# An attention and feed-forward kernel: own order of work at the end of the program, and the last batch's odd norms on VectorE

## The chip, the cores and the metric

The kernel runs on one core of a Trainium2 chip. The metric is device time in microseconds for one launch. The engines named below are TensorE (PE, with its weight loads PEld), VectorE (DVE), ScalarE (ACT), GpSimd (POOL) and SyncE (SP, which only issues transfers here). Matrix products go to PSUM, which has eight banks of 128 x 512 float32; everything else lives in SBUF.

## The reference

For each of 8 batches of 256 rows of 256 features: a layer norm, multi-head attention (16 heads of 64, one shared key and value head, one extra null key, a bias per head, causal and padding masks), an output projection with a layer norm behind it, and then a feed-forward block with dequantised weights. Cut to what matters:

```python
xn = layernorm(x, g_in)
q = (xn @ Wq).reshape(b, n, H, DH).transpose(0, 2, 1, 3) * scale
sim = jnp.einsum('bhid,bjd->bhij', q, k) + bias          # masked
attn = jax.nn.softmax(sim, axis=-1)
out = jnp.einsum('bhij,bjd->bhid', attn, v)
out = out.transpose(0, 2, 1, 3).reshape(b, n, INNER) @ Wo
a = layernorm(out, g_out)
h = (a - mu) * jax.lax.rsqrt(var + EPS) * ln_gamma + ln_beta
y = jax.nn.silu(h @ w1 + fc1_bias)
z = y @ w2 + fc2_bias
result = x + a + 0.5 * z
```

## The kernel before

Batches are numbered 0 to 7 (B is 8), heads are taken in pairs, p = 0 to 7, and two pairs make a couple. Every product is made of three float32r matmuls (`three`, L1100 to L1102: high by high, low by high, high by low), so each left and right side is split into a high part (on ACT) and a low part (on DVE or POOL).

One pair of heads passes the engines like this. PE makes the scores in the banks S_ps0 and S_ps1 (L1197). DVE adds the bias row from `score` and takes the minimum (`shift`, L927). ACT takes the exponential with its sum (L643), DVE the reciprocal of the sums (`denominators`, L935). Then the even head is normalised on ACT (`normalise_even`, L652) and the odd head on POOL (`normalise_odd`, L514); only in batch 0 is the odd head normalised on DVE (L942). PE transposes both (`transposes`, L1212, six transposes in T_ps), ACT (L662) and DVE (L951) copy them out as pT, and for each couple PE multiplies them with the values (`values`, L1231, in O_ps); ACT (`o_high`, L672) and DVE (`o_low`, L957) split the result. POOL also prepares the bias rows of the next pair (`bias_scores`, L475), takes every inverse square root (`power`, L479), and makes y_l (`y_low`, L505) and the rows that are added at the end (`base_rows`, L497 and L500).

The other work of a batch consists of jobs, which PE runs between the pairs in the banks G_ps0 to G_ps2: X (transposes of the normalised input), KV, Q (four), W (the output projection, two jobs of 8 head pairs, one for each half of the rows), HT (transposes of the twice normalised rows `hn`, L1120), F1 (first layer, four jobs of 12 matmuls) and F2 (second layer, two jobs of 24 matmuls). A table written by hand (`STEADY`, `SPECIAL`) says at which pair and side each job stands, how many batches it lags, and in which bank it lands; all engines read that one table. Work of several batches overlaps: while batch b attends, the feed-forward of batches b-1 and b-2 is done. Each engine takes its instructions strictly in its own order and waits on semaphores.

Batch number 8 in the table has no attention. It finishes pair 7 of batch 7 (`last_pairs`), and does W, HT, F1 and F2 of batch 7 and F2 of batch 6. Between the W jobs and HT lies a chain that PE waits for: statistics of both W banks (L863, L856, L858), inverse root on POOL, norm (L876), the factor g_out (L880), statistics again (L885), inverse root on POOL, norm (L894). The kernel fills two places there with dummy transposes (`STAY_WARM`, 14 and 14).

Below, T(p) means the six transposes of pair p, V(q) the `values` of couple q, o(q) its split.

Of the kernel before, what the change touches and what calls it, by code (L numbers as in the profile page):

```python
# [73 lines left out]
    B: [(2, "A", "W", 0, 1, 1), (3, "A", "W", 1, 1, 2), (3, "B", "F2", 0, 2, 0), (4, "B", "F2", 1, 2, 1),  # L74
        (5, "A", "HT", 0, 1, 0), (PAIRS, "A", "F1", 0, 1, 2), (PAIRS, "A", "F1", 1, 1, 1),
        (PAIRS, "A", "F1", 2, 1, 0), (PAIRS, "A", "F1", 3, 1, 2), (PAIRS, "A", "F2", 0, 1, 1),
        (PAIRS, "A", "F2", 1, 1, 0)],
# [6 lines left out]

STAY_WARM = (14, 14)
# [45 lines left out]
def build(nc, x, bias_rows, mask_rows, wq, wkv, wo, q1, s1, q2, s2, columns, rows, out):  # L131
    with ExitStack() as ctx:
# [78 lines left out]
        G_ps = [psum(f"G_ps{i}", [P, 512]) for i in range(G_BANKS)]  # L211
# [76 lines left out]

        def last_bank(t):

            return [job[5] for job in timetable(B) if job[2:5] == ("F2", t, B - 1)][0]
# [13 lines left out]
        def steps(b):  # L305

            return range(2, PAIRS) if isinstance(b, int) and b == B else range(PAIRS)

        def pair_runs(b, p):

            return not isinstance(b, int) or 0 <= PAIRS * b + p < PAIRS * B

# [125 lines left out]
        def _(pool):  # L438
# [89 lines left out]
            def batch(b):  # L528
# [14 lines left out]
                for p in range(PAIRS):  # L543
# [27 lines left out]
                    if attends(b) and not (isinstance(b, int) and b == 0):  # L571
                        normalise_odd(b, p)
# [15 lines left out]
        def _(act):  # L588
# [106 lines left out]
            def batch(b):  # L695
# [57 lines left out]
                if isinstance(b, int) and b == B:  # L753
                    last_feed_forward()

            def last_pairs():

                o_high(B, -2)
                even_transposed(B, -1)
                hidden(3, B - 2)  # L760
                o_high(B, -1)
                hidden_high(3, B - 2)
# [13 lines left out]
        def _(dve):  # L776
# [213 lines left out]
            def batch(b):  # L990
# [23 lines left out]
                for p in steps(b):  # L1014
# [32 lines left out]
                    if attends(b):  # L1047
                        denominators(b, p)
                        if isinstance(b, int) and b == 0:
                            normalise_odd(b, p)  # L1050
# [10 lines left out]
                if isinstance(b, int) and b == B:  # L1061
                    last_feed_forward()

            def last_pairs():

                o_low(B, -2)
                odd_transposed(B, -1)
                low("F1", 3, B - 2, bank_of("F1", 3, B - 1))
                hidden_value(3, B - 2)
                o_low(B, -1)  # L1070

# [23 lines left out]
        def _(pe):  # L1095
# [8 lines left out]
            def job(kind, j, c, g_bank, b, tiles=None):  # L1104
                bank = G_ps[g_bank]
                before = bank_before(kind, j, c, b)
                if before and not (tiles and 0 not in tiles):

                    pe.wait_ge(emptied[before[0]], before[1])
                if kind == "X":  # L1110
# [29 lines left out]
                elif kind == "W":  # L1140
# [3 lines left out]
                    for p in range(PAIRS):  # L1144
                        if p == 0:

                            pe.wait_ge(o_split, COUPLES * (c + 1) - 1)
                        if p == PAIRS - 2:
# [92 lines left out]
            def batch(b):  # L1241
                if isinstance(b, int) and b == -1:
# [9 lines left out]
                    return  # L1252
                for p in range(PAIRS):
                    if attends(b):
                        scores(b, p)
# [3 lines left out]
                    if isinstance(b, int) and b == B and p == 0:  # L1259


                        job("F2", 0, B - 2, bank_of("F2", 0, B), B, range(FM - 4))
                    if isinstance(b, int) and b == B and p == 5:
                        warm_up(STAY_WARM[0])
                    for n in jobs_a(b, p):
                        job(*n, b, rest(n, b))
                    if pair_runs(b, p - 1):
                        transposes(b, p - 1)
                    for n in jobs_b(b, p):
                        job(*n, b, rest(n, b))  # L1270
                    if p % 2 == 1 and pair_runs(b, p - 2):
                        values(b, p // 2 - 1)
                    if isinstance(b, int) and b == B and p == 0:
                        job("F2", 0, B - 2, bank_of("F2", 0, B), B, range(FM - 4, FM - 2))
                if isinstance(b, int) and b == B:
                    warm_up(STAY_WARM[1])
                    last_feed_forward()

            def rest(job_, b):

                return range(FM - 2, FM) if isinstance(b, int) and b == B and job_[:2] == ("F2", 0) else None
# [47 lines left out]
```

## Time and profile before

| | |
|---|---|
| median of 3 runs | 430.92 us (430.62, 430.92, 433.46) |
| the profiled execution's own time | 433.36 us |
| its span, first to last instruction | 431.6 us |
| mean granted TensorE clock | 0.972 |
| PE busy | 389.5 us |
| DVE busy | 306.4 us |
| ACT busy | 286.9 us |
| POOL busy | 333.8 us |

The profiled execution has 1.76 us outside its span, and its own time lies at the upper end of the three runs. Its rows give durations and waits; times are counted from the start of its span. In a row of the time line the first number is the start, the second the length, and the brackets hold the idle time of the engine ahead of it and what ended that. Records of matmuls overlap, so their spacing and not their length is what each costs.

### The profile page before, as it was taken

The page shows a single profiled execution, that of the slowest core. Times are in us where ns is not written, and L with a number is a line of the kernel's source. Part 1 is how long each engine was busy: PE and PEld are TensorE (multiplying, and loading weights), DVE is VectorE, ACT ScalarE, POOL GpSimd, SP SyncE. Part 2 cuts the span into 40 slices and gives each one's busy share as a digit, 9 for nine tenths or more (in the row PEclk, how much of TensorE's full clock was granted, in tenths as well). Part 3 has the DMA queues.
Part 4 walks back from the last instruction along what each step waited for, and adds up shares of the span by engine and source line. Part 5 has one row for each costly group of instructions (what it writes and reads, how often), then busy time and mean ns, then how long its engine had stood idle before and what let it go on. Part 6 is the DMA issues. An engine that isn't in the chain of part 4 may idle for free.

```text
span 431.6 us, 11210 instructions
## 1 busy us (share of the span) xinstructions
PE 389.5 (90%) x3500; PEld 347.9 (81%) x3500; DVE 306.4 (71%) x1050; ACT 286.9 (66%) x871; POOL 333.8 (77%) x401
## 2 busy tenths in 40 slices
PE   5576896969999999999899998999899999888995
PEld 5575875958889987989799987999798979767995
DVE  4477997676885788567876788487876786566554
ACT  2385797667684788568874878487766785577122
POOL 4259837788996799769996899769987899588243
PEclk9669998998999999999999999999999999989999
DMA  7653230100000110010000100010000000000000
GB/s 230 228 220 109 99 123 18 36 2 2 28 3 2 50 27 0 0 28 21 27 0 12 36 27 0 0 49 16 11 0 12 12 27 2 14 12 26 2 25 26
DMA packets 12764, 16.86 MB, mean 39 GB/s; under 512 B 2368, under 2 KB 10816, under 8 KB 12608
## 3 DMA queue, kind: packets, MB, share of 16 engines
q1 hardware_dynamic: 11872, 14.59, 10.5%
q10 hardware_dynamic: 864, 1.92, 1.3%
q8 instruction: 15, 0.25, 0.2%
q14 instruction: 13, 0.11, 0.1%
HBM read 14.41 MB, written 2.10 MB: 38 GB/s over the span
## 4 chain that ended last, share of the span: by engine, by line
PE 55%; POOL 15%; DVE 9%; issue 8%; ACT 1%; POOLq 1%; DVEq 0%; ACTq 0%
PE G_ps L1100 11%; PE G_ps L1102 10%; PE G_ps L1101 10%; PE O_ps L1231 8%; PE S_ps L1197 8%; PE T_ps L1212 6%; POOL score L514 5%; POOL score L475 3%; POOL y_l L505 2%; POOL x_rs L479 1%; DVE score L927 1%; DVE pT L951 1%; DVE o_l L957 1%; DVE scratch L827 1%; DVE x_st L900 1%
## 5 line engine op out<-in xcount | busy, mean ns | idle before, releaser
L643 ACT ACTIVATE score<-score,neg_max 128x129 f32<-128x129 f32 (+1 forms) x256 | 113.4, 446 | 19.6 <-DVE neg_max L927 19.2
L475 POOL TENSOR_TENSOR score<-maskrow,bias 128x386 f32<-128x386 f32 x128 | 120.9, 966 | 3.0 <-PE T_ps L1212 1.3
L514 POOL TENSOR_SCALAR score<-score,rdenom 128x128 f32<-128x128 f32 x112 | 91.9, 831 | 21.1 <-DVE rdenom L935 20.1
L927 DVE CUSTOM_DVE_ANT_0 score<-S_ps,score 128x129 f32<-128x129 f32 (+1 forms) x256 | 76.4, 354 | 41.0 <-PE S_ps L1197 22.4
L652 ACT ACTIVATE score<-score,rdenom 128x128 f32<-128x128 f32 (+1 forms) x128 | 51.1, 448 | 34.6 <-DVE rdenom L935 34.6
L1212 PE MATMUL T_ps<-ident,score 128*128 128x128 f32 x384 | 54.4, 279 | 18.2 <-POOL score L514 13.9
L1212 PEld LDWEIGHTS T_ps<-ident,score 128*128 128x128 f32 x384 | 43.3, 143 | 23.0 <-issue 21.8
L1231 PE MATMUL O_ps<-pT,v_live 128*64 128x256 f32 (+1 forms) x512 | 51.9, 348 | 0.0
L643 ACT ACTIVATION_READ_ACCUMULATOR score<-score,neg_max 128x1 f32 x256 | 48.2, 188 | 0.0
L1197 PE MATMUL S_ps<-k_h,q_h 64*128 64x130 f32 (+1 forms) x256 | 43.4, 335 | 4.3 <-DVE neg_max L927 2.2
L1231 PEld LDWEIGHTS O_ps<-pT,v_live 128*64 128x64 f32 x512 | 33.5, 143 | 15.6 <-issue 5.7
L662 ACT ACTIVATE pT<-T_ps 128x384 f32<-128x384 f32 x64 | 30.6, 477 | 20.5 <-PE T_ps L1212 20.4
L1100 PE MATMUL G_ps<-xT_h,wq_h 128*128 128x256 f32 x128 | 40.1, 313 | 3.3 <-DVE k_l L1006 3.0
L1100 PE MATMUL G_ps<-w_h,y_h 128*128 128x256 f32 x128 | 37.5, 293 | 2.1 <-POOL y_l L505 2.1
L1100 PE MATMUL G_ps<-hT_h,w_h 128*128 128x256 f32 x128 | 38.9, 304 | 0.0
L505 POOL TENSOR_TENSOR y_l<-scratch,y_h 128x512 fp32r<-128x512 f32 x28 | 35.9, 1284 | 3.8 <-ACT y_h L636 3.8
L951 DVE COPY pT<-T_ps 128x384 f32<-128x384 f32 x64 | 35.3, 552 | 3.0 <-PE T_ps L1212 2.8
L1100 PE MATMUL G_ps<-wo_h,o_h 128*128 128x256 f32 x128 | 37.4, 292 | 0.0
L1101 PE MATMUL G_ps<-xT_l,wq_h 128*128 128x256 f32 x128 | 37.2, 290 | 0.0
L1197 PEld LDWEIGHTS S_ps<-k_h,q_h 64*128 64x128 f32 x256 | 25.0, 192 | 14.9 <-issue 7.7
L1102 PE MATMUL G_ps<-xT_h,wq_l 128*128 128x256 f32 x128 | 37.1, 290 | 0.0
L1197 PE MATMUL S_ps<-k_l,q_h 64*128 64x130 f32 (+1 forms) x256 | 36.7, 282 | 0.0
(113 smaller groups left out, 1140.6 us busy)
## 6 DMA issues: line engine op xcount, KB each, us to landing
xs<-in_x SPq DMA_DIRECT2D x8, 256.0 KB, 2.9
scratch<-in_q SPq DMA_DIRECT2D x4, 512.0 KB, 3.5
scratch<-in_s SPq DMA_DIRECT2D x4, 512.0 KB, 4.8
scratch<-in_x SPq DMA_DIRECT2D x8, 256.0 KB, 2.8
out_rows<-out_sb SPq DMA_DIRECT2D x16, 128.0 KB, 1.7
bias<-in_bias_rows SPq DMA_DIRECT2D x1, 1544.0 KB, 7.4
scratch<-in_wq SPq DMA_DIRECT2D x2, 512.0 KB, 10.9
scratch<-in_wo SPq DMA_DIRECT2D x2, 512.0 KB, 3.5
```

Source lines behind the costliest of these rows:

```text
L475: g.tensor_tensor(score[:, h % RING, :], maskrow[:, :], bias[:, h, :], ALU.subtract).then_inc(score_bias, 1)
L505: g.tensor_tensor(y_l[:, 2 * j:2 * j + 2, :], t_slot(j, c), view(y_h[:, 2 * j:2 * j + 2, :]), ALU.subtract).then_inc(y_split, 1)
L514: i = g.tensor_scalar(score[:, s, c:c + w], score[:, s, c:c + w], rdenom[:, s, qt:qt + 1], None, ALU.mult)
L643: a.activation(score[:, s, c:c + w], score[:, s, c:c + w], ACT.Exp, bias=neg_max[:, s, qt:qt + 1], scale=-1.0, accum_out=denom[:, s, qt:qt ...
L652: i = a.activation(score[:, s, c:c + w], score[:, s, c:c + w], ACT.Copy, scale=rdenom[:, s, qt:qt + 1])
L927: v.tensor_tensor_reduce(out=score[:, s, c:c + w], in0=S_ps[i][:, s0:s0 + w], in1=score[:, s, c:c + w], scale=1.0, scalar=3.0e38, op0=ALU. ...
L1100: mm(dst, lhs_h, rhs_h, start=first, stop=False)
L1101: mm(dst, lhs_h, rhs_l, start=False, stop=False)
L1102: return mm(dst, lhs_l, rhs_h, start=False, stop=last)
L1197: last = mm(S_ps[i][:, s0:s0 + w], q[r, p, cols], k[r, 0:w], start=n == 0, stop=n == 2)
L1212: last = nc.tensor.transpose(T_ps[i][:, c * P:(c + 1) * P], score[:, s, a:a + P], ident[:, :])
L1231: last = mm(O_ps[DH * i:DH * (i + 1), pair * N + kt * P:(pair + 1) * N], v_live[:, kt, :], pT[:, slot + i, kt * N:N + kt * P], start=kt == ...
```

## The change

1. Batch 7's odd heads are normalised on DVE as in batch 0 (`dve_normalises`), right behind the reciprocals, and no longer on POOL.
2. PE's part of batch 8 is written out on its own (`last_projections`): T(7), four of eight head pairs of W 0, V(3), the rest of both W jobs in pieces, then F2 of batch 6, with HT before its last 12 matmuls. The W jobs land in the score banks S_ps0 and S_ps1, which are free by then (banks 3 and 4 of the table), and so do the last two F1 jobs.
3. The 14 + 14 dummy transposes (`STAY_WARM`) are gone.
4. DVE's chain behind the W jobs is written out (`last_norms`), in another order, and the two sums of F2 of batch 6 stand on either side of the low part of HT. In `last_pairs` the F1 value of job 3 is taken first on DVE, and `hidden_high` comes before `o_high` on ACT.

```diff
-    B: [(2, "A", "W", 0, 1, 1), (3, "A", "W", 1, 1, 2), (3, "B", "F2", 0, 2, 0), (4, "B", "F2", 1, 2, 1),
-        (5, "A", "HT", 0, 1, 0), (PAIRS, "A", "F1", 0, 1, 2), (PAIRS, "A", "F1", 1, 1, 1),
-        (PAIRS, "A", "F1", 2, 1, 0), (PAIRS, "A", "F1", 3, 1, 2), (PAIRS, "A", "F2", 0, 1, 1),
-        (PAIRS, "A", "F2", 1, 1, 0)],
+    B: [(0, "A", "W", 0, 1, 3), (0, "A", "W", 1, 1, 4), (0, "A", "F2", 0, 2, 1), (0, "A", "F2", 1, 2, 0),
+        (0, "A", "HT", 0, 1, 2), (PAIRS, "A", "F1", 0, 1, 1), (PAIRS, "A", "F1", 1, 1, 0),
+        (PAIRS, "A", "F1", 2, 1, 3), (PAIRS, "A", "F1", 3, 1, 4), (PAIRS, "A", "F2", 0, 1, 2),
+        (PAIRS, "A", "F2", 1, 1, 1)],
...
-STAY_WARM = (14, 14)
...
-        G_ps = [psum(f"G_ps{i}", [P, 512]) for i in range(G_BANKS)]
+        G_ps = [psum(f"G_ps{i}", [P, 512]) for i in range(G_BANKS)] + S_ps
...
+        def dve_normalises(b):
+
+            return isinstance(b, int) and b in (0, B - 1)
...
-                    if attends(b) and not (isinstance(b, int) and b == 0):
+                    if attends(b) and not dve_normalises(b):
                         normalise_odd(b, p)
...
                 hidden(3, B - 2)
+                hidden_high(3, B - 2)
                 o_high(B, -1)
-                hidden_high(3, B - 2)
...
                         denominators(b, p)
-                        if isinstance(b, int) and b == 0:
+                        if dve_normalises(b):
                             normalise_odd(b, p)
...
+                low("F1", 3, B - 2, bank_of("F1", 3, B - 1))
                 o_low(B, -2)
                 odd_transposed(B, -1)
-                low("F1", 3, B - 2, bank_of("F1", 3, B - 1))
                 hidden_value(3, B - 2)
                 o_low(B, -1)
+
+            def last_norms():
+
+                attention_stats(0, B - 1, G_ps[bank_of("W", 0, B)])
+                attention_norm(0, B)
+                h_statistics(0, B)
+                attention_stats(1, B - 1, G_ps[bank_of("W", 1, B)])
+                h_norm(0, B)
+                attention_norm(1, B)
+                h_statistics(1, B)
+                h_norm(1, B)
+                low("F2", 0, B - 2, first_bank(0))
+                low("HT", 0, B - 1, bank_of("HT", 0, B))
+                low("F2", 1, B - 2, first_bank(1))
...
+                elif g_bank >= G_BANKS:
+
+                    pe.wait_ge(shifted, 4 * PAIRS * B)
...
-                    for p in range(PAIRS):
-                        if p == 0:
+                    for p in tiles or range(PAIRS):
+                        if tiles:
+                            pe.wait_ge(o_split, COUPLES * c + p // 2 + 1)
+                        elif p == 0:
...
+            def last_projections():
+
+                def rows(t, lo, hi):
+                    job("W", t, B - 1, bank_of("W", t, B), B, range(lo, hi))
+
+                def f2(t, lo, hi):
+                    job("F2", t, B - 2, first_bank(t), B, range(lo, hi))
+
+                transposes(B, -1)
+                rows(0, 0, 4)
+                values(B, -1)
+                rows(0, 4, 6)
+                rows(1, 0, 4)
+                rows(0, 6, 8)
+                rows(1, 4, 6)
+                rows(1, 6, 8)
+                f2(0, 0, FM)
+                f2(1, 0, FM // 2)
+                job("HT", 0, B - 1, bank_of("HT", 0, B), B)
+                f2(1, FM // 2, FM)
```

How this moves the instructions, at three places. First, PE behind V(2) of batch 7, before (w2, y are F2's, T_ps the transposes, O_ps the values; dots stand where rows that repeat are left out):

```order
L1100 MATMUL G_ps0<-w2_h,y_h 128x256
L1101 MATMUL G_ps0<-w2_l,y_h 128x256
L1102 MATMUL G_ps0<-w2_h,y_l 128x256
...
L1212 MATMUL T_ps0<-ident,score 128x128 x3
L1212 MATMUL T_ps1<-ident,score 128x128 x3
L1100 MATMUL G_ps0<-w2_h,y_h 128x256
...
L1231 MATMUL O_ps<-pT,v_live 64x256 x2
...
L1100 MATMUL G_ps1<-wo_h,o_h 128x256
```

and now:

```order
L1239 MATMUL T_ps0<-ident,score 128x128 x3
L1239 MATMUL T_ps1<-ident,score 128x128 x3
L1122 MATMUL S_ps0<-wo_h,o_h 128x256
L1123 MATMUL S_ps0<-wo_l,o_h 128x256
L1124 MATMUL S_ps0<-wo_h,o_l 128x256
...
L1258 MATMUL O_ps<-pT,v_live 64x256 x2
...
L1122 MATMUL S_ps0<-wo_h,o_h 128x256
L1123 MATMUL S_ps0<-wo_l,o_h 128x256
```

T(7) now stands first, with 12 matmuls of W between it and V(3) where 6 of F2 stood. Second, DVE in pair 4 of batch 7, between the statistics of h and the scores of the next pair, before:

```order
L858 TENSOR_SCALAR h_var<-h_mv 128x1
L951 COPY pT<-T_ps1 128x384
L935 RECIPROCAL rdenom<-denom 128x4
L894 TENSOR_SCALAR scratch<-scratch,h_mv,h_rs 128x256 x2
L927 ISA score,neg_max<-S_ps0,score 128x129
```

and now:

```order
L865 TENSOR_SCALAR h_var<-h_mv 128x1
L958 COPY pT<-T_ps1 128x384
L942 RECIPROCAL rdenom<-denom 128x4
L949 TENSOR_SCALAR score<-score,rdenom 128x128
L949 TENSOR_SCALAR score<-score,rdenom 128x256
L901 TENSOR_SCALAR scratch<-scratch,h_mv,h_rs 128x256 x2
L934 ISA score,neg_max<-S_ps0,score 128x129
```

The two pieces of the odd norm stand ahead of the two norms of h that HT waits for. Third, DVE's chain at the end, as it is now:

```order
L892 BN_STATS h_st<-scratch 128x6
L863 BN_AGGR h_mv<-h_st 128x2
L865 TENSOR_SCALAR h_var<-h_mv 128x1
L870 BN_STATS a_st<-S_ps1 128x6
L863 BN_AGGR a_mv<-a_st 128x2
L865 TENSOR_SCALAR a_var<-a_mv 128x1
L901 TENSOR_SCALAR scratch<-scratch,h_mv,h_rs 128x256
L883 TENSOR_SCALAR scratch<-S_ps1,a_mv,a_rs 128x256
```

The first half's statistics of h now stand ahead of the second half's statistics of W, where before they stood behind them, and the sum for F2 no longer stands inside the chain.

## Rows read from the trace of the kernel before

**Rows 1.** The page, part 1: busy us, share of the span, instructions.
```profile
PE 389.5 (90%) x3500; PEld 347.9 (81%) x3500; DVE 306.4 (71%) x1050; ACT 286.9 (66%) x871; POOL 333.8 (77%) x401
```

**Rows 2.** Time line of PE: start, length, what it is, [idle before it, what ended that].
```profile
355.18 0.85 PE L1212 MATMUL T_ps<-ident,score 128*128 128x128 f32 x6 [0.24 <-POOL score L514]
...
379.21 0.63 PE L1120 MATMUL G_ps<-ident,scratch 128*128 128x128 f32 x4 [2.27 <-DVE scratch L894]
380.26 1.52 PE L1212 MATMUL T_ps<-ident,score 128*128 128x128 f32 x6 [0.42 <-POOL score L514]
...
397.81 0.84 PE L1212 MATMUL T_ps<-ident,score 128*128 128x128 f32 x6 [0.66 <-POOL score L514]
...
399.85 1.52 PE L1231 MATMUL O_ps<-pT,v_live 128*64 128x256 f32 x16
...
412.66 0.63 PE L1120 MATMUL G_ps<-ident,scratch 128*128 128x128 f32 x4 [0.38 <-DVE scratch L894]
...
414.79 0.36 PE L1100 MATMUL G_ps<-hT_h,w_h 128*128 128x256 f32 x1
```

**Rows 3.** Time line of DVE, the chain between the W jobs and HT.
```profile
404.44 0.43 DVE L863 BATCH_NORM_STATS2 a_st<-G_ps 128x6 f32<-128x256 f32 x1 [1.54 <-PE G_ps L1102]
...
406.07 0.55 DVE L876 TENSOR_SCALAR scratch<-G_ps,a_mv,a_rs 128x256 f32<-128x256 f32 x1 [0.69 <-POOL a_rs L479]
...
407.26 0.43 DVE L863 BATCH_NORM_STATS2 a_st<-G_ps 128x6 f32<-128x256 f32 x1 [0.19 <-PE G_ps L1102]
...
412.10 0.41 DVE L894 TENSOR_SCALAR scratch<-scratch,h_mv,h_rs 128x256 f32<-128x256 f32 x1 [0.44 <-POOL h_rs L479]
```

**Rows 4.** Time line of DVE, pair 4 of batch 7.
```profile
378.18 0.17 DVE L935 RECIPROCAL rdenom<-denom 128x4 f32<-128x4 f32 x1
378.27 0.80 DVE L894 TENSOR_SCALAR scratch<-scratch,h_mv,h_rs 128x256 f32<-128x256 f32 x2
```

**Rows 5.** Time line of POOL, batch 7.
```profile
377.86 0.55 POOL L479 TENSOR_TENSOR h_rs<-h_var,halves 128x1 f32<-128x1 f32 x1 [2.34 <-DVE h_var L858]
...
380.08 1.83 POOL L475 TENSOR_TENSOR score<-maskrow,bias 128x386 f32<-128x386 f32 x2
...
394.18 1.18 POOL L497 TENSOR_TENSOR scratch<-scratch,row_sb 128x256 f32<-128x256 f32 x1
```

**Rows 6.** Groups of DVE by line and shape, whole span: count, busy us, mean ns, idle before.
```profile
L942 DVE TENSOR_SCALAR score<-score,rdenom 128x256 f32<-128x256 f32 x8 | 5.6, 694 | 0.0
L942 DVE TENSOR_SCALAR score<-score,rdenom 128x128 f32<-128x128 f32 x8 | 3.7, 467 | 0.3
L957 DVE SCALAR_TENSOR_TENSOR o_l<-O_ps,col_sb,o_h 128x512 fp32r<-128x512 f32 x32 | 23.9, 747 | 2.5 <-ACT o_h L672 2.5
```

**Rows 7.** Time line of DVE in batch 0: the shortest and the longest odd norm.
```profile
24.45 0.55 DVE L942 TENSOR_SCALAR score<-score,rdenom 128x128 f32<-128x128 f32 x2
...
37.56 1.90 DVE L942 TENSOR_SCALAR score<-score,rdenom 128x128 f32<-128x128 f32 x2
```

**Rows 8.** Groups of DVE from 340 to 400 us: the SiLU product.
```profile
L849 DVE SCALAR_TENSOR_TENSOR scratch<-scratch 128x512 f32<-128x512 f32 x7 | 7.1, 1020 | 0.7 <-ACT scratch L628 0.6
```

**Rows 9.** Time line of ACT: even norm of pair 7, high part of couple 2.
```profile
394.03 0.79 ACT L652 ACTIVATE score<-score,rdenom 128x128 f32<-128x128 f32 x2
...
395.64 0.69 ACT L672 ACTIVATE o_h<-O_ps,col_sb 128x512 fp32r<-128x512 f32 x1 [0.20 <-PE O_ps L1231]
```

**Rows 10.** Time line of PE: two other long idle times.
```profile
39.60 0.85 PE L1212 MATMUL T_ps<-ident,score 128*128 128x128 f32 x6 [2.44 <-DVE score L942]
71.29 0.85 PE L1212 MATMUL T_ps<-ident,score 128*128 128x128 f32 x6 [2.31 <-POOL score L514]
```

**Rows 11.** Stretches: length, PE busy (count), granted clock, DMA share, GB/s.
```profile
14.00:28.00 14.00, 9.46 (x51) 0.52 0.54 192
...
379.80:383.30 3.50, 3.08 (x17) 0.51 0.00 0
384.00:431.00 47.00, 40.90 (x346) 1.00 0.06 18
```

More of the change, by code:

```diff
@@ L287, in jobs_b, with first_bank @@
             return [job[2:] for job in timetable(b) if job[0] == p and job[1] == "B"]
+        def first_bank(t):
+            return [job[5] for job in timetable(B) if job[2:5] == ("F2", t, B - 2)][0]
         def last_bank(t):
@@ L305, in steps @@
         def steps(b):
-            return range(2, PAIRS) if isinstance(b, int) and b == B else range(PAIRS)
+            return [] if isinstance(b, int) and b == B else range(PAIRS)
         def pair_runs(b, p):
             return not isinstance(b, int) or 0 <= PAIRS * b + p < PAIRS * B
+        def dve_normalises(b):
+            return isinstance(b, int) and b in (0, B - 1)
         def gate(eng, passed):
@@ L753, in batch @@
                 if isinstance(b, int) and b == B:
+                    high("HT", 0, B - 1, bank_of("HT", 0, B))
                     last_feed_forward()
@@ L1061, in batch @@
                 if isinstance(b, int) and b == B:
+                    last_norms()
                     last_feed_forward()
             def last_pairs():
+                low("F1", 3, B - 2, bank_of("F1", 3, B - 1))
                 o_low(B, -2)
                 odd_transposed(B, -1)
-                low("F1", 3, B - 2, bank_of("F1", 3, B - 1))
                 hidden_value(3, B - 2)
                 o_low(B, -1)
+            def last_norms():
[10 more added lines that the diff above has]
+                low("F2", 1, B - 2, first_bank(1))
             def last_feed_forward():
@@ L1143, in job @@
                         chunk_split(pe, 3)
-                    for p in range(PAIRS):
-                        if p == 0:
+                    for p in tiles or range(PAIRS):
+                        if tiles:
+                            pe.wait_ge(o_split, COUPLES * c + p // 2 + 1)
+                        elif p == 0:
                             pe.wait_ge(o_split, COUPLES * (c + 1) - 1)
-                        if p == PAIRS - 2:
+                        elif p == PAIRS - 2:
                             pe.wait_ge(o_split, COUPLES * (c + 1))
@@ L1252, in batch @@
                     return
+                if isinstance(b, int) and b >= B:
+                    if b == B:
+                        last_projections()
+                        last_feed_forward()
+                    return
                 for p in range(PAIRS):
-                    if attends(b):
-                        scores(b, p)
+                    scores(b, p)
                     if isinstance(b, int) and b == 0 and p == 1:
                         chunk_split(pe, 1)
[L1259 to L1264, printed above, removed]
                     for n in jobs_a(b, p):
-                        job(*n, b, rest(n, b))
+                        job(*n, b)
                     if pair_runs(b, p - 1):
@@ L1269, in batch @@
                     for n in jobs_b(b, p):
-                        job(*n, b, rest(n, b))
+                        job(*n, b)
                     if p % 2 == 1 and pair_runs(b, p - 2):
                         values(b, p // 2 - 1)
[L1273 to L1281, printed above, removed]
+            def last_projections():
[15 more added lines that the diff above has]
+                f2(1, FM // 2, FM)
             def last_feed_forward():
```

## The prediction

> **What bounds the kernel now.** I read the page's busy shares first. PE works 389.5 of 431.6 us [rows 1], so the steady part is PE's; the change does not touch it. I then read PE's time line for the last 80 us, looking only at rows with idle time in brackets, because only such a wait, or an order of work that delays the last result, can give anything back. In batch 7 PE waits for POOL's odd norms ahead of T(0), T(4) and T(7), and 2.27 us for the norms of h that HT transposes [rows 2]. At the end there is little idle time, yet the end is not bound by PE's work: from V(3) at 399.85 every step hangs on the one before it (V(3), both W jobs, DVE's chain, HT, F1) [rows 2, 3]. F2 of batch 6 and the dummy transposes only fill the chain. So what counts is when V(3) starts, how long W and the chain take, and at which clock F1 runs. From the start of F1 at 414.79 [rows 2] to the end of the span lie 16.8 us, whose order and operands the change leaves as they are (other banks only), so they move as one piece.
>
> **Step 1, T(0).** It waits 0.24 us for POOL's odd norm [rows 2]. With that norm on DVE the wait goes: -0.2.
>
> **Step 2, T(7) and V(3).** T(7) starts at 397.81 because PE first does 12 matmuls of F2 and then waits for POOL [rows 2]. In the new order it follows V(2) directly and needs only the two norms of pair 7. The even one runs on ACT from 394.03 to 394.82 [rows 9]; its exponentials come some 0.3 us later than now, since DVE has the odd norm of pair 6 ahead of two SiLU products. I put T(7) at 395.4, 2.4 earlier. V(3) gains less, since now DVE is in its way. On DVE the reciprocal of pair 7 is there at about 393.6. Behind it stand the odd norm at its mean of 0.47 + 0.69 = 1.16 [rows 6] (to 394.8) and the SiLU product of F1 job 2 at 1.02 [rows 8] (to 395.8). ACT then makes its high part and o(2)'s, each about as long as the 0.69 of the row [rows 9] with a small overlap (to 397.1). DVE makes the low part at 0.75 [rows 6] and the copy of pT at about 0.5 (to 398.3). V(3) starts there instead of at 399.85: -1.6. Bounds: without any collision between DVE and POOL, 0.6 us less for the norm, -2.2; with POOL's y_l and base rows, 1.18 us [rows 5], ahead of both DVE steps, -1.0. I take the value from the means, as POOL is busy there in both kernels.
>
> **Step 3, W.** Now 4.59 us pass from V(3) to the first statistics of W (399.85 to 404.44) [rows 2, 3], for V(3) and the 24 matmuls of W 0. Later V(3) is again followed by 24 matmuls before W 0 is full: 6 of W 0, 12 of W 1, 6 of W 0. The 12 that moved ahead of V(3) are covered by the copies of pT. o(3) needs 0.69 + 0.75 us behind V(3) [rows 6, 9] while 18 matmuls at 0.12 us (the 48 of W take 5.8 us between V(3)'s end and the second statistics at 407.26 [rows 2, 3]) hide it. 0. W 1 is full only 12 matmuls (1.4 us) later, instead of 24.
>
> **Step 4, the chain.** Now 8.22 us pass from the first statistics to HT (404.44 to 412.66) [rows 2, 3], of which the last 5.40 follow the second statistics, which wait for PE. In the new order nothing waits for PE; DVE's own line is the bound. The first half takes 1.63 us to its norm [rows 3] and about 2.0 more for norm, factor and second statistics; the second half then takes the 5.40 less 0.3 (the sum of F2, now behind) and less 0.3 (the first half's statistics, now ahead). That is 3.6 + 4.8 = 8.4: +0.15. The score banks cost nothing: their last reader is DVE's `shift` of pair 7, ahead of the reciprocal at 393.6.
>
> **Step 5, the removed filling.** The dummy transposes go, and PE is free after V(3), 36 matmuls of W and 36 of F2: 398.3 + 1.45 + 72 x 0.12 = 408.4. HT comes at about 411, so PE idles 2.6 us. What that does to the clock is the largest open item. The trace has three idle times of this length before work at full clock: 2.44 us ahead of 39.60, with no fall; 2.31 us ahead of 71.29, with a stretch at half clock (1.2 GHz) soon behind it; 2.27 us ahead of 379.21 [rows 10, 2], with half clock from 379.80 to 383.30, after which 2.4 GHz held to the end [rows 11]. T(4) took 1.52 us there and 0.85 elsewhere [rows 2]. Two of three fell. A fall costs half of PE's busy time in it, 3.08 / 2 = 1.5 us [rows 11]. Here it would hit the 12 last matmuls of F2, which then stand in front of F1 for 2.8 us instead of 1.4, and the first of F1. I take the fall: +1.5; the other end is 0. At full clock these 12 matmuls just cover the split of HT (HT to F1 takes 2.13 us now [rows 2]).
>
> **Step 6, the odd norms of batch 7.** POOL loses eight pairs of instructions, DVE gains eight. In most pairs DVE has idle time behind, as before the scores of pairs 1, 3 and 4. The bad place is pair 4: the new norm stands ahead of the norms of h (378.27, 0.80 for two) [rows 4], for which HT and PE wait. The reciprocal ends at 378.35 [rows 4]; POOL's last root ends at 378.41 [rows 5] and its next instructions are now bias rows, 1.83 us for two [rows 5], formerly behind the odd norm. Both engines start together. In batch 0 the same pair took DVE from 0.55 to 1.90 us [rows 7], longer where POOL worked beside it. At the mean of 1.16, the norms of h end at 380.35, HT starts at 380.5 and T(4) at 381.0 instead of 380.26: +0.7, which PE carries on to pair 7, as ACT and DVE follow it there. At 0.55 it is +0.05, at 1.90 +1.4.
>
> Here the row shows that the operation can last over three times its shortest. The Trainium skill (SBUF — State Buffer, section "Who interferes with whom") says that a VectorE copy or tensor_scalar in a two-port mode and a GpSimd instruction exclude one another, and that the later one waits for the whole of the earlier. Applied to each half of the norm against both bias rows it gives the upper end above; the rule speaks against this step of the change.
>
> **Sum**, against the profiled execution: -0.2 - 1.6 + 0 + 0.15 + 1.5 + 0.7 = +0.55 us. That execution took 433.36 us for a span of 431.6, the median of the runs is 430.92. I put the sum on the median: **431.5 us**.
>
> **The rivals.**
> A. PE keeps 2.4 GHz across the idle time at the end. For it: the idle time ahead of 39.60 [rows 10], and ten microseconds of dense work before it. Against: the two others. It gives 431.5 - 1.5 = 430.0.
> B. As A, and DVE's norms meet no POOL instruction: DVE might win the start in pair 4 by 0.06 us. Step 6 is +0.05, step 2 is -2.2, in all -0.2 - 2.2 + 0.15 + 0.05 = -2.2: 428.7. Against: POOL is free earlier in every pair and so runs into DVE more often.
> C. Slower: in pair 4, POOL goes first. HT then comes after four idle microseconds and the half clock stretch doesn't end at 383.3. From 14 to 28 us, where PE was busy only 9.46 of 14 us, it held at half clock throughout [rows 11]. The price is +1.4 instead of +0.7, and a second stretch at 1.5: 431.5 + 0.7 + 1.5 = 433.7. It decides once HT starts later than about 381.
> D. The order does nothing measurable, because the chain is where it was (8.4 against 8.2) and V(3)'s gain is eaten by ACT: 430.9 to 431.2. I count it within the forecast's range.
>
> **Chances.** Forecast with D 0.45, A 0.27, B 0.11, C 0.17. The range reaches from between B and A to most of C: 428.9 to 433.3; outside are about half of B and a third of C, and what the runs' own spread (430.62 to 433.46) may add. One per cent, 4.3 us, is about what a measurement of this kernel can tell from no change. Faster by more would need twice the best case, slower by more C and another stretch: 0.03 and 0.04, so 0.93 for within 1%.
>
> **What would show it.** T(7) at about 395.4 and V(3) at 398.3 (step 2; if V(3) is at 397.7 the collisions are absent). The first W statistics 4.6 us behind V(3) (step 3), HT 8.4 us behind these (step 4). An idle PE of 2.5 us or more ahead of HT, and a granted clock of 0.5 in the work behind it (step 5); a clock of 1.0 there makes it A. The odd norm of pair 4 lasting over 1 us, HT of pair 5 behind 380.3 (step 6). The forecast is wrong if any of these falls out by over 1 us, and most easily by the clock.

## The result and the profile after

The changed kernel takes 436.50 us (median of 4 runs, 434.82 to 439.59) against 432.19 us of the kernel before on the same chip: ratio 1.010, 95% interval 1.0061 to 1.0139. A second set of runs gave 436.99 us (6 runs, 435.13 to 440.55) against 432.88 (29 runs), ratio 1.0116 [1.007, 1.0162]. It is slower by about 1%, where 431.5 was forecast and 433.3 was the end of the range.

The profiled run took 434.88 us with a span of 433.1. The page's first part stands against [rows 1]:

```profile
PE 387.5 (89%) x3472; PEld 348.1 (80%) x3472; DVE 314.5 (73%) x1066; ACT 286.7 (66%) x871; POOL 320.6 (74%) x385
```

PE has 28 instructions and 2.0 us less, POOL 16 and 13.2 us less, DVE 16 more and 8.1 us more. These are the dummy transposes that went and the eight odd norms that changed engine; where the time went the page doesn't tell.

PE's time line, rows that answer to [rows 2]: start, length, what, [idle before, what ended it].

```profile
353.31 0.81 PE L1239 MATMUL T_ps<-ident,score 128*128 128x128 f32 x6
...
381.00 1.09 PE L1145 MATMUL G_ps<-ident,scratch 128*128 128x128 f32 x4 [5.43 <-DVE scratch L901]
381.88 1.49 PE L1239 MATMUL T_ps<-ident,score 128*128 128x128 f32 x6
...
396.60 0.84 PE L1239 MATMUL T_ps<-ident,score 128*128 128x128 f32 x6 [0.70 <-ACT score L658]
...
399.93 1.52 PE L1258 MATMUL O_ps<-pT,v_live 128*64 128x256 f32 x16 [1.10 <-DVE pT L958]
...
413.66 0.63 PE L1145 MATMUL G_ps<-ident,scratch 128*128 128x128 f32 x4 [3.54 <-DVE scratch L901]
```

The waits for POOL are gone ahead of T(0) and T(7), as meant. But the idle time ahead of HT of pair 5 grew from 2.27 to 5.43 us, V(3) waits for DVE's copy, and the last HT comes after 3.54 idle us.

Absolute times mislead in this kernel, because stretches at half clock (1.2 GHz), which differ from run to run in batches 0 to 2, move all that follows: in the fourteen profiles of this study, of kernels that are alike up to there, batch 7 begins anywhere from 348.7 to 352.2 us. So I measure from the start of batch 7's first transposes (T(-1), pair 7 of batch 6: at 350.17 before, at 348.69 after), in us behind it:

| | before | changed | changed, again | forecast |
|---|---|---|---|---|
| T(0) | 5.01 | 4.62 | 4.61 | 4.8 |
| HT of pair 5 | 29.04 | 32.31 | 32.28 | 29.7 |
| T(7) | 47.64 | 47.91 | 48.49 | 45.7 |
| V(3) | 49.68 | 51.24 | 51.80 | 48.6 |
| first statistics of W | 54.27 | 55.82 | 56.30 | 53.2 |
| last HT | 62.49 | 64.97 | 65.44 | 61.5 |
| end | 81.43 | 84.41 | 86.40 | 82.0 |

(The forecast's column lays its steps on the column before: steps 1 and 6 and the -2.4 at T(7), then -0.2 - 1.6 + 0.7 = -1.1 at V(3), and steps 4 and 5 behind it.) The changed kernel takes 3.0 to 5.0 us more from T(-1) to its end, the forecast 0.55. Three places hold it.

**Pair 4 of batch 7.** DVE's time line, then POOL's, of the changed kernel:

```profile
376.80 0.17 DVE L942 RECIPROCAL rdenom<-denom 128x4 f32<-128x4 f32 x1
377.01 1.96 DVE L949 TENSOR_SCALAR score<-score,rdenom 128x128 f32<-128x128 f32 x2
378.89 1.96 DVE L901 TENSOR_SCALAR scratch<-scratch,h_mv,h_rs 128x256 f32<-128x256 f32 x2
```

```profile
376.48 0.55 POOL L485 TENSOR_TENSOR h_rs<-h_var,halves 128x1 f32<-128x1 f32 x1 [4.73 <-DVE h_var L865]
376.99 3.71 POOL L481 TENSOR_TENSOR score<-maskrow,bias 128x386 f32<-128x386 f32 x4
```

Before, POOL made two bias rows behind its odd norm [rows 5]. Now no odd norm stands between the bias rows of pair 6 and those of pair 7, and POOL makes four in a row. DVE's four instructions, two halves of the odd norm and the two norms of h, start with them and end with them: the odd norm takes 1.96 us, and the norms of h 1.96 us instead of 0.80 [rows 4]. Each of DVE's lasts 0.96 to 1.08 us and each of POOL's 0.87 to 1.05, so DVE advances one instruction for each of POOL's, and POOL pays next to nothing (3.71 us for its four, 3.62 where nothing of DVE runs beside them, below). From the start of the reciprocal to HT pass 4.20 us, formerly 1.03 (378.18 to 379.21, [rows 4, 2]).

**The last chain.** POOL's time line behind V(3), of the changed kernel:

```profile
405.54 0.55 POOL L485 TENSOR_TENSOR a_rs<-a_var,halves 128x1 f32<-128x1 f32 x1 [3.24 <-DVE a_var L865]
409.04 0.55 POOL L485 TENSOR_TENSOR a_rs<-a_var,halves 128x1 f32<-128x1 f32 x1 [2.95 <-DVE a_var L865]
409.55 0.55 POOL L485 TENSOR_TENSOR h_rs<-h_var,halves 128x1 f32<-128x1 f32 x1
412.52 0.55 POOL L485 TENSOR_TENSOR h_rs<-h_var,halves 128x1 f32<-128x1 f32 x1 [2.42 <-DVE h_var L865]
```

and the instruction on DVE that waits for the third root:

```profile
410.14 0.41 DVE L901 TENSOR_SCALAR scratch<-scratch,h_mv,h_rs 128x256 f32<-128x256 f32 x1 [1.18 <-POOL h_rs L485]
```

DVE now has the first half's h variance ready at 408.1, but POOL's program still takes both a roots first, so the first h root waits for the second half's statistics. DVE idles 1.18 us. The chain takes 9.15 us (404.51 to 413.66) instead of 8.22 [rows 3, 2].

**The clock behind the last HT.** Two stretches of the changed kernel: length, busy time of each engine, granted clock, DMA share, GB/s.

```profile
377.30:384.10 6.80, 3.10 (x14) 2.53 (x16) 5.29 (x14) 3.31 (x12) 4.87 (x6) 0.50 0.00 0
414.90:418.40 3.50, 3.50 (x19) 3.50 (x19) 1.12 (x2) 0.02 (x1) 1.38 (x2) 0.51 0.19 62
```

Columns of engines are PE, PEld, DVE, ACT, POOL. The stretch of batch 7 is twice as long as in [rows 11], though its first half falls on idle time of PE: from HT of pair 5 to the scores of pair 6, which stand behind T(4) and V(1), pass 4.16 us, formerly 4.67. A second stretch hits the last F2 matmuls and the start of F1, after the idle time of 3.54 us.

### The profile page after: what moved, and what is told of

Its sections match the earlier page's. It is cut to its first block, busy times and chain, and to the rows that moved or that the text cites. A ratio compares the mean times of both kernels' runs of the same rounds, so it can differ in the third digit from the quotient of the medians.

```text
span 433.1 us, 11150 instructions
## 1 busy us (share of the span) xinstructions
PE 387.5 (89%) x3472; PEld 348.1 (80%) x3472; DVE 314.5 (73%) x1066; ACT 286.7 (66%) x871; POOL 320.6 (74%) x385
## 4 chain that ended last, share of the span: by engine, by line
PE 54%; DVE 15%; POOL 14%; issue 10%; ACT 3%; DMA 2%; POOLq 1%; DVEq 0%; SPq 0%; ACTq 0%
PE G_ps L1122 11%; PE G_ps L1123 9%; PE G_ps L1124 9%; PE S_ps L1224 8%; PE O_ps L1258 7%; PE T_ps L1239 7%; POOL score L520 4%; POOL score L481 4%; DMA scratch<-in_wq 2%; DVE pT L958 2%; DVE score L949 2%; POOL y_l L511 2%; DVE score L934 1%; POOL x_rs L485 1%; ACT score L649 1%
## 5 line engine op out<-in xcount | busy, mean ns | idle before, releaser
L520 POOL TENSOR_SCALAR score<-score,rdenom 128x128 f32<-128x128 f32 x96 | 79.0, 834 | 15.9 <-DVE rdenom L942 15.1
L1239 PE MATMUL T_ps<-ident,score 128*128 128x128 f32 x384 | 55.8, 283 | 16.8 <-POOL score L520 11.8
L1239 PEld LDWEIGHTS T_ps<-ident,score 128*128 128x128 f32 x384 | 44.5, 145 | 21.1 <-issue 19.1
L1258 PE MATMUL O_ps<-pT,v_live 128*64 128x256 f32 (+1 forms) x512 | 49.9, 338 | 1.1 <-DVE pT L958 1.1
L1258 PEld LDWEIGHTS O_ps<-pT,v_live 128*64 128x64 f32 x512 | 32.5, 139 | 16.2 <-issue 6.0
L1122 PE MATMUL G_ps<-hT_h,w_h 128*128 128x256 f32 x120 | 37.1, 309 | 0.0
L1124 PE MATMUL G_ps<-w_h,y_l 128*128 128x256 f32 x128 | 36.1, 282 | 0.0
```

The costliest lines, as they stand in the source:

```text
L520: i = g.tensor_scalar(score[:, s, c:c + w], score[:, s, c:c + w], rdenom[:, s, qt:qt + 1], None, ALU.mult)
L1122: mm(dst, lhs_h, rhs_h, start=first, stop=False)
L1124: return mm(dst, lhs_l, rhs_h, start=False, stop=last)
L1239: last = nc.tensor.transpose(T_ps[i][:, c * P:(c + 1) * P], score[:, s, a:a + P], ident[:, :])
L1258: last = mm(O_ps[DH * i:DH * (i + 1), pair * N + kt * P:(pair + 1) * N], v_live[:, kt, :], pT[:, slot + i, kt * N:N + kt * P], start=kt == ...
```

## The experiments

The medians stand with their ratio to the kernel before and its 95% interval. (In these sets the kernel before had medians of 432.57, 433.52 and 432.88 us over 27 to 35 runs; the 430.92 of the first three runs lay 1.6 to 2.6 us under that.)

**The end alone.** The changed kernel with batch 7's odd norms on POOL as before:

```diff
-            return isinstance(b, int) and b in (0, B - 1)
+            return isinstance(b, int) and b == 0
```

> The changed kernel, but batch 7's odd heads are normalised on POOL again: the new end alone. Theory (most of the loss is made in pair 4 of batch 7, where DVE's norms stand behind POOL's bias rows): HT in pair 5 waits about 2.3 us as before, not 5.4; the end alone still costs something, as V(3) gains little (POOL's odd norm of pair 7 is late) and the idle PE ahead of HT brings a stretch at half clock: ratio to before 1.002 to 1.005. Rival (the new end makes the loss): ratio 1.010, as the whole change.

435.41 us, ratio 1.0071 [1.0038, 1.0104]. HT of pair 5 is back at 29.04, but T(7) waits for POOL and stands at 47.30, V(3) at 49.46; so without the odd norms the new order gains almost nothing at V(3), 0.2 us.

```profile
396.90 0.85 PE L1239 MATMUL T_ps<-ident,score 128*128 128x128 f32 x6 [2.20 <-POOL score L520]
```

The last HT is at 63.37 (idle before it 3.71, half clock behind it), the end at 82.90. The new end is by itself a loss, and above the 1.002 to 1.005 expected (the interval reaches down to 1.0038), so nothing shows that pair 4 makes most of the whole, as the expectation had it.

**The norms alone.** The kernel before with batch 7's odd norms on DVE:

```diff
-                    if attends(b) and not (isinstance(b, int) and b == 0):
+                    if attends(b) and not (isinstance(b, int) and b in (0, B - 1)):
...
-                        if isinstance(b, int) and b == 0:
+                        if isinstance(b, int) and b in (0, B - 1):
```

> The kernel before, with batch 7's odd heads normalised on DVE: the norms alone. Theory: HT in pair 5 is 3 us later behind an idle PE of over 5 us, T(7) is taken 1 to 2 us earlier relative to its pair since it does not wait for POOL, and the end keeps full clock: ratio 1.003 to 1.008. Rival (the new end makes the loss): ratio 0.998 to 1.001.

435.19 us, ratio 1.0047 [1.0017, 1.0078]. HT of pair 5 at 32.41, V(3) at 52.02, the end at 83.62. The wait of pair 5 is the same without any of the new end:

```profile
382.39 1.09 PE L1120 MATMUL G_ps<-ident,scratch 128*128 128x128 f32 x4 [5.43 <-DVE scratch L894]
```

Both halves of the change cost, 0.7% and 0.5%, and their sum agrees with the whole, 1.0 to 1.2%.

**POOL held back in pair 4.** The changed kernel, with POOL waiting for the norms of h before the bias rows:

```diff
+                        if isinstance(b, int) and b == B - 1 and p == 5:
+                            pool.wait_ge(hn_ready, TT * b)
```

> The changed kernel, with POOL waiting in pair 5 of batch 7 for DVE's norms of h before it makes the bias rows of pairs 6 and 7, so that nothing of POOL runs beside them. Theory: the odd norm of pair 4 takes 0.55 us instead of 1.96, the two norms of h 0.8 instead of 1.96; HT comes 2.6 us earlier, and the time falls by 2 to 4 us against the changed kernel: ratio to before 0.999 to 1.004. Rival (the durations are DVE's own, or the delay is absorbed later): no change, ratio 1.010.

434.74 us, ratio 1.0047 [1.002, 1.0074]. The same two groups of DVE with no bias rows beside them, and POOL's rows after them:

```profile
377.65 0.55 DVE L951 TENSOR_SCALAR score<-score,rdenom 128x128 f32<-128x128 f32 x2
378.11 0.73 DVE L903 TENSOR_SCALAR scratch<-scratch,h_mv,h_rs 128x256 f32<-128x256 f32 x2
```

```profile
378.92 3.62 POOL L481 TENSOR_TENSOR score<-maskrow,bias 128x386 f32<-128x386 f32 x4 [1.25 <-DVE scratch L903]
```

HT of pair 5 is at 29.74 instead of 32.31, and V(3) at 49.78. This settles what held DVE. The ratio lies just above the 0.999 to 1.004 expected. The profiled run's end, 84.65, shows no gain, because here the half clock behind the last HT lasted twice as long (411.8 to 418.7).

**Idle time filled.** The changed kernel with dummy transposes ahead of the last HT:

```diff
+                warm_up(26)
                 job("HT", 0, B - 1, bank_of("HT", 0, B), B)
```

> The changed kernel, with 26 dummy transposes on PE ahead of the last HT (about 3 us of work where PE is idle for 3.5). Theory (the idle time ahead of HT costs a stretch at half clock): the granted clock behind HT stays at 1.0 and F1 starts 1.2 to 1.5 us earlier: ratio to before 1.006. Rival (the clock falls for another reason, or its cost is hidden): the stretch remains or the time stays, ratio 1.010.

435.94 us, ratio 1.0091 [1.0057, 1.0125]. The idle time ahead of HT is 0.91 us and no half clock follows:

```profile
410.45 3.00 PE L1266 MATMUL T_ps<-ident 128*128 128x128 f32 x26
...
414.36 0.63 PE L1145 MATMUL G_ps<-ident,scratch 128*128 128x128 f32 x4 [0.91 <-DVE scratch L901]
```

From HT to the end it takes 18.24 us instead of 19.44, so 1.2 us less in the profile. The times don't resolve it (1.0091 against 1.010 and 1.0116, where 1.006 was expected).

**The kernel before without its filling.** Both `warm_up(STAY_WARM[...])` left out of the kernel before.

> The kernel before without its 14 and 14 dummy transposes at the end. Theory (idle PE ahead of HT brings half clock behind it, and this costs what the changed kernel loses there): PE idles 2.1 us ahead of HT, a stretch at half clock follows in some or all runs, and F1 to the end takes 0.5 to 1.5 us longer: ratio 1.001 to 1.004. Rival (the filling only holds F1 back by its own length): ratio 0.999 to 1.000.

434.02 us, ratio 1.0037 [1.0008, 1.0067]. V(3), the statistics and HT keep their places within 0.35 us (49.36, 53.94, 62.16), and only the clock behind HT differs, with a stretch at half clock of the longer kind:

```profile
412.40:419.00 6.60, 5.61 (x26) 5.64 (x27) 1.49 (x3) 0.75 (x2) 2.35 (x4) 0.50 0.06 18
```

From HT to the end it takes 21.24 us instead of 18.94. The idle time before it was 1.90 us. That is what leaving out the filling costs in the old order, shown by itself.

**Roots in DVE's order.** The changed kernel, in which POOL takes each half's h root as soon as DVE has its variance:

```diff
+                        if p == 3 and isinstance(b, int) and b == B:
+                            pool.wait_ge(h_vare, TT * (b - 1) + 1)
+                            power(h_rs[:, 0:1], h_var[:, 0:1], 1).then_inc(h_rstd, 1)
...
-                        if p == 4:
+                        if p == 4 and isinstance(b, int) and b == B:
+                            pool.wait_ge(h_vare, TT * (b - 1) + 2)
+                            power(h_rs[:, 1:2], h_var[:, 1:2], 1).then_inc(h_rstd, 1)
+                        elif p == 4:
```

> The changed kernel, with POOL's four inverse roots at the end in the order in which DVE's new chain makes their inputs (first half's a, first half's h, second half's a, second half's h). Theory: the chain from V(3) to the last HT takes 13.7 us because POOL still takes the second half's a ahead of the first half's h; in the right order it falls by 0.7 to 0.9 us, PE's idle time ahead of HT to 2.7 us, and the ratio to before stays near 1.006, as the half clock behind HT stays. Rival (DVE's own line is the bound of the chain): 13.7 us and 3.5 us idle stay.

435.32 us, ratio 1.0055 [1.0022, 1.0087]. The order is now a, h, a, h:

```profile
407.26 0.55 POOL L485 TENSOR_TENSOR a_rs<-a_var,halves 128x1 f32<-128x1 f32 x1 [3.15 <-DVE a_var L871]
409.90 0.55 POOL L485 TENSOR_TENSOR h_rs<-h_var,halves 128x1 f32<-128x1 f32 x1 [2.09 <-DVE h_var L871]
410.75 0.68 POOL L485 TENSOR_TENSOR a_rs<-a_var,halves 128x1 f32<-128x1 f32 x1 [0.30 <-DVE a_var L871]
413.52 0.55 POOL L485 TENSOR_TENSOR h_rs<-h_var,halves 128x1 f32<-128x1 f32 x1 [2.10 <-DVE h_var L871]
```

The chain takes 8.44 us instead of 9.15: the 8.4 that the forecast had worked out for DVE's line. The rest of the run again had the long half clock (idle 3.03, HT to end 21.23).

**New end, ordered roots, filling, norms on POOL.** The end alone, with the roots in DVE's order and `warm_up(22)` ahead of the last HT.

> The new end with batch 7's odd norms on POOL, POOL's roots in the right order and 22 dummy transposes ahead of the last HT: what is wrong with the end, mended. Theory: T(7) and V(3) as in the run with the end alone (V(3) 49.5 us behind the first transposes of batch 7), HT 13.0 us behind V(3), the rest 18.2 us at full clock, in all 80.7 us against 81.4 of before: ratio 0.997 to 1.000. Rival (another cost in the new end, such as its banks): ratio above 1.003.

434.62 us, ratio 1.0024 [0.9989, 1.0059]. V(3) at 49.83, chain 8.61, HT to end 18.35, no half clock at the end, which comes at 81.37 (80.7 expected). Against the end alone (1.0071) the order of the roots and the filling give 2 us back in the medians, whose intervals overlap, and 1.5 in the profiles. What is left is no better than the kernel before: V(3) is where it was, and HT, at 63.02, is 0.5 us later. The interval holds both 1 and the rival's 1.003.

**Late norms.** The same, with DVE's odd norms in pairs 6 and 7 of batch 7 only:

```diff
-            return isinstance(b, int) and b in (0, B - 1)
+            return isinstance(b, int) and (b == 0 or b == B - 1 and p >= 6)
...
```

> As the mended end (roots in the right order, 22 dummy transposes), with the odd norms of pairs 6 and 7 of batch 7 on DVE and those of pairs 0 to 5 on POOL. Theory (DVE's norms only hurt in pair 4, beside POOL's bias rows, and help in pair 7): HT of pair 5 as before, T(7) 46.4 us behind the first transposes of batch 7 instead of 47.6, V(3) at 49.3, the whole 80.4 us: ratio 0.995 to 0.999. Rival (DVE's norms in pairs 6 and 7 delay V(3) by as much as POOL's): as the run before this one.

432.57 us, ratio 0.9985 [0.9954, 1.0016]. HT of pair 5 stays at 29.04, and now the order does what step 2 wanted: T(7) at 45.25 (-2.4), V(3) at 48.68 (-1.0), HT at 61.66, the end at 80.56, 0.9 us earlier than in the kernel before. (Batch 7 begins at 351.94 in this profile.)

```profile
397.19 0.84 PE L1245 MATMUL T_ps<-ident,score 128*128 128x128 f32 x6 [0.70 <-ACT score L664]
...
400.62 1.52 PE L1264 MATMUL O_ps<-pT,v_live 128*64 128x256 f32 x16 [1.22 <-DVE pT L964]
```

The time shows no difference that can be measured.

**The path to V(3) first.** The late norms version, with DVE's low part of o(2) and pair 7's copy ahead of the SiLU product of F1 job 2, and ACT's high part of that job behind its copy:

```diff
-                low("F1", 3, B - 2, bank_of("F1", 3, B - 1))
                 o_low(B, -2)
                 odd_transposed(B, -1)
+                hidden_value(2, B - 2)
+                low("F1", 3, B - 2, bank_of("F1", 3, B - 1))
...
```

> The late norms version (ordered roots, idle time filled, VectorE's norms only for pairs 6 and 7) with the path to V(3) first: VectorE makes o(2)'s low part and pair 7's copy ahead of the SiLU product of F1 job 2. If V(3) is late in the changed kernel because VectorE's line stands ahead of pair 7's copy, V(3) comes 1.9 to 2.2 us behind T(7) instead of 2.9, 1 us earlier against the start of batch 7 than in that version (52.2 instead of 53.2), and the end 0.5 to 1 us earlier. The rival, ScalarE's line is the bound there (its copies, even norm and o(2)'s high part), gives no change of V(3).

431.48 us, ratio 0.999 [0.9959, 1.0022]. PE's time line:

```profile
394.40 0.84 PE L1247 MATMUL T_ps<-ident,score 128*128 128x128 f32 x6 [0.70 <-ACT score L664]
396.55 1.52 PE L1266 MATMUL O_ps<-pT,v_live 128*64 128x256 f32 x16
```

V(3) comes 2.15 us behind T(7) instead of 3.43: DVE's line had been its bound, and now PE's own 12 matmuls of W are. It stands at 46.97, 1.7 us earlier than in the version it was made from, and of this the edit makes 1.3; the other 0.4 is there at T(7) already (44.82 against 45.25), since V(1) took 1.93 instead of 2.34 us at the end of pair 4's half clock. But the first statistics come only 0.5 us earlier (52.71), 5.74 us behind V(3) instead of 4.50, and counted from T(7) they stand where they did (7.89 us, formerly 7.93). The work taken off the path to V(3) stands on the next one, to o(3):

```profile
399.70 0.67 ACT L684 ACTIVATE o_h<-O_ps,col_sb 128x512 fp32r<-128x512 f32 x1
...
400.41 0.75 DVE L971 SCALAR_TENSOR_TENSOR o_l<-O_ps,col_sb,o_h 128x512 fp32r<-128x512 f32 x1 [1.28 <-ACT o_h L684]
```

V(3) ended at 398.1, yet ACT splits it from 399.70 only, behind a high part of F1 that waited for DVE. Expected were 1 us at V(3) and 0.5 to 1 at the end. (The 2.9 us and 53.2 that the expectation gives for the late norms version are not its V(3), which has 3.43 and 48.68.) The profile has 1.7 and 1.1 (79.42), the times nothing. And the 1.1 is not the edit's: 0.4 is V(1)'s, and 0.6 comes behind the last HT (18.26 against 18.90), where this profile shows one wait of PE for POOL's y_l and the late norms version two.

**Filling ahead of HT of pair 5.** The late norms version with 17 dummy transposes there:

```diff
+                    if isinstance(b, int) and b == B - 1 and p == 5:
+                        pe.wait_ge(pT_even, PAIRS * b + 4)
+                        pe.wait_ge(pT_odd, PAIRS * b + 4)
+                        warm_up(17)
```

> The late norms version, with 17 dummy transposes ahead of the HT of pair 5 in batch 7, so that PE hardly idles there. If idle time ahead of HT brings the half clock stretch behind it, that stretch near the start of batch 7 + 30 us is gone, T(4) takes 0.85 instead of 1.51 us and T(7) comes 0.5 to 1.5 us earlier against the start of the batch. The rival, the stretch comes from the sparse work of the whole batch, leaves it where it was.

431.58 us, ratio 0.9984 [0.996, 1.0008]. The stretch at half clock stayed, as the rival said, though T(4) takes 0.86 us:

```profile
377.05 3.30 PE L1272 MATMUL T_ps<-ident 128*128 128x128 f32 x17 [1.47 <-DVE pT L964]
380.14 1.06 PE L1151 MATMUL G_ps<-ident,scratch 128*128 128x128 f32 x4
380.99 0.86 PE L1245 MATMUL T_ps<-ident,score 128*128 128x128 f32 x6
```

The clock falls at 377.6 to 377.7, with the filling under way, and the 17 transposes take 3.30 us, where the 22 at the end took 2.56 at full clock. The stretch merely falls on the filling instead of on T(4) and V(1). HT comes 2.3 us later, and T(7) at 45.85, 0.6 us later than in the late norms version and not 0.5 to 1.5 earlier. Filling these idle microseconds doesn't remove the stretch in pair 4; whether the 1.47 idle us that are left ahead of the filling bring it, or the thin work of the whole batch, the run doesn't tell apart.

**Both.** The path to V(3) first and this filling together.

> Both of the last two edits at once. If they are separate, the end comes 1 to 2.5 us earlier against the start of batch 7 than in the late norms version (80.6), and the ratio to the kernel before is 0.993 to 0.997. If VectorE's or POOL's lines bound the end whatever PE's clock is, no more than the path to V(3) alone gives.

432.09 us, ratio 0.9983 [0.9954, 1.0013]. V(3) is 2.15 us behind T(7) here too, but the end is at 81.07, later than with the first edit alone, where 1 to 2.5 us less than 80.6 was expected. There were no two gains to add: the first statistics come 7.87 us behind T(7) (45.85), as in all of these versions (7.82 to 7.93), whatever stands between. Four versions of the mended kernel thus lie between 0.9983 and 0.9990, each with an interval that holds 1. None is shown to beat the kernel before.

**The changed kernel again.** Unchanged.

> The changed kernel once more, to narrow its ratio. My theory (half clock stretches that come in one or two lengths behind an unfilled idle time, both norm groups of pair 4 held up by four bias rows of POOL, the root order) gives 435.5 to 438, a ratio of 1.007 to 1.013, with the last chain again 9.1 to 9.2 us from the first statistics to HT. The rival, that the time is set by the chip's mood alone, gives a ratio within 0.3% of 1.

Ratio 1.0116 [1.007, 1.0162]. Its profiled run took 440.46 us, 5.6 more than the first. The chain is again 9.14 us and the idle time ahead of HT 3.74. Of the 5.6 us, 3.5 lie ahead of batch 7 (it begins at 352.20 against 348.69), 0.6 in T(4) and V(1) at half clock, and 1.5 behind the last HT, where the stretch is of the longer kind:

```profile
416.60:423.50 6.90, 5.86 (x29) 5.89 (x30) 1.86 (x4) 0.60 (x1) 1.87 (x4) 0.53 0.12 40
```

## Why the prediction was wrong, by its steps

The forecast's sum was +0.55 on the profiled run; from T(-1) to the end it was +3.0. V(3) is 2.7 later than forecast (+1.56 against -1.1), the chain 0.8 longer, and the part behind HT 1.0 better in this profiled run (+0.5 against +1.5). That is 2.7 + 0.8 - 1.0 = 2.4, the difference. In the second profile the part behind HT was +2.0 and the end +5.0; the median of the runs, some 4 us above the kernel before, lies between.

**Step 6 failed, and most.** It priced pair 4 at +0.7 with a top of +1.4; measured +3.27 at HT of pair 5 (+3.37 with the norms alone, +0.70 with POOL held back). Two things were missed. I took the mean of batch 0's norms though its longest, 1.90 at 37.56 [rows 7], was the one that started with bias rows (POOL at 37.48, 1.83 us for two); in batch 7 the odd norm takes 1.96 and 2.01 us where it starts with bias rows and 0.55 where POOL does nothing. And I put POOL's bias rows at two, as before, without asking what POOL does once its odd norm is gone: it runs on to the next pair's rows, so that the norms of h, which I had left at 0.80, are held as well (+1.16). The Trainium skill (SBUF — State Buffer, section "Who interferes with whom") says that a VectorE tensor_scalar in a two-port mode and a GpSimd instruction lock each other out for their whole length, and that whoever issues first decides. For DVE beside the bias rows the trace agrees with the first part, one of POOL's 0.93 us to each of DVE's; beside POOL's own scaling it does not (last section), and the measurement decides. The upper end that I had drawn from it applied the rule to two of DVE's four instructions. Rival C named the place, and its sum, +2.75, lies near the +3.0 of the first profile, but partly by luck: its price for pair 4, +1.4, is less than half of the measured one, and the longer stretch that it set at 1.5 came, and cost nothing that can be seen in pair 4 (4.16 and 4.77 us from HT to the scores of pair 6, formerly 4.67).

**PE carried it on.** The same step said that PE carries the delay to pair 7, and it does. With HT in time (late norms) T(7) stands at 45.25, with HT 3.27 and 3.24 us late at 47.91 and 48.49, so 2.7 and 3.2 us arrive. From the scores of pair 6 to T(7) all three take 11.44 to 11.45 us; the 0.6 us that the first profile lacks is V(1), 1.94 us instead of 2.34 and 2.55, as its half clock ended sooner.

**Step 2 had its mechanism; its V(3) came at the poor end.** T(7) follows V(2) and waits for ACT alone, as said. Where nothing else is late it came 2.4 earlier, as forecast, and V(3) 1.0 earlier, the lower bound instead of 1.6: V(3) follows T(7) by 3.43 us there and 3.33 in the changed kernel, not 2.9. DVE's norm, SiLU product and low part fill the time, and putting the copy first took 1.3 us off that distance.

**Step 1** was right: the wait is gone, 0.39 instead of 0.2. **Step 3** too: 4.58 us from V(3) to the first statistics (4.59).

**Step 4 failed by an engine left out.** Its 8.4 us is right for DVE's line (8.44 with ordered roots). I wrote that nothing but DVE bounds the chain and didn't follow POOL's queue, where the change had moved nothing: +0.93 instead of +0.15.

**Step 5 had its mechanism.** The idle time was forecast at 2.6 us, though the forecast's own times give 2.9 (398.3 + 4.6 + 8.4 = 411.3, less 408.4); it was 3.54, the rest being mostly step 4, and the half clock came. All six profiles without filling ahead of the last HT (idle 1.90 to 3.75 us) show half clock behind it, all seven with filling (idle 0.22 to 0.91, and the kernel before with 0.38) show none. The size was half right: from HT to the end a stretch of 3.5 us costs some 1.2 us (19.44 against 18.24), one of 6.8 us 2.1 to 2.3 (21.0 to 21.2 against 18.9), and the forecast knew only the first. These pairs are alike in PE's waits for POOL's y_l. Without half clock that piece takes 18.2 to 18.4 us in three profiles, with one such wait, and 18.8 to 19.0 in five, with two, so the forecast was also wrong that it moves as one piece; what chooses between them stays open. The kernel before is of the second kind, which is why a stretch that costs 1.2 shows as +0.5.

**The base.** The sum was put on 430.92, the median of three runs. Larger sets have 432.2 to 433.5, so 1.3 to 2.6 us of the miss in absolute time belong to no step. As a ratio the forecast was 1.001 against 1.010 to 1.012.

The edits account for the loss: POOL and DVE in pair 4 about 2 us in the time (1.0047 for the norms alone), roots and missing filling another 2 (1.0071 to 1.0024), each with an interval of over 1 us to both sides. Not settled is what chooses between a short and a long half clock stretch behind the last HT: both occur with the same instructions ahead of them. In pair 4 the length goes with the edit, 6.8 us in all six profiles with DVE's norms there (with POOL held back too) and 3.4 to 3.5 in all eight without; why, and what starts the stretch, stays open.

## What to carry to other kernels

When work leaves an engine, ask what that engine does next with the free time: here POOL ran two steps' bias rows together and locked out the very engine that had taken its work. When two engines pass values back and forth and one of them gets a new order, write out the other's queue too, since an unchanged order is then a wrong one. And a price read from a mean should first be split by what the neighbour was doing in each instance.

## What the runs showed of the hardware

- DVE's scaling of [128, 128] or [128, 256] by values for each partition keeps step with POOL's additions of [128, 386]: one instruction each, 0.96 to 1.08 us on DVE beside 0.87 to 1.05 on POOL, against 0.55 and 0.73 us for two when POOL stands still. Beside POOL's own scaling the norms of h took 0.80 for two [rows 4], in this and the six batches before it alike, so not every POOL instruction holds DVE:

```profile
378.56 1.56 POOL L514 TENSOR_SCALAR score<-score,rdenom 128x128 f32<-128x128 f32 x2
```

- From batch 7 on half clock comes in stretches of about 3.5 or 6.9 us here. It can begin on filling that is under way (377.6, late norms with filling) or on idle time, and the stretches of the early batches vary between runs of the same instructions. That moves the start of batch 7 by up to 3.5 us, which is 3.5 of the 5.5 us between the spans of the changed kernel's two profiles (433.1 and 438.6).
